# Graph attention on one core: the mask bias moves from VectorE to ScalarE, and VectorE masks ahead of its other work

### Which function is being tuned?

```python
h = jax.nn.relu(concat([x, adj @ x]) @ W1)
h = jax.nn.relu(concat([h, adj @ h]) @ W2)
x = layernorm(x + h)
# attention
S = adj + jnp.eye(n)
h = x @ W
scores = h @ U @ h.T
mask = S > 0
scores = jnp.where(mask, scores, -jnp.inf)
att = jax.nn.softmax(scores, axis=-1)
att = att * mask
x = layernorm(x + (S * att) @ h)
```

### Which lines change?

The bias of a chunk is now `Relu(1 - 2^126 * S)`, which is 1 where `S` is 0 and 0 where there is an edge; ScalarE makes it, one chunk ahead, into four buffers in place of two. `M` is scaled by 2^-90, so the scores are, and VectorE computes `(score - bias) * 2^90`, which puts about -2^90 at each masked place. In a step, ScalarE rounds a turned chunk before it makes the bias, and the copy of a bounced chunk comes behind. VectorE does the block transpose of a bounced chunk, then the mask (and maximum), and after it the low part of a turned chunk, the row sums and the row additions, which all stood ahead of the mask. `pm` loses its ninth buffer. Which chunks are bounced stays as it was.

```diff
-                    copy(M[:, :, HI, :], mP).then_inc(m_hi, 1)
+                    nc.scalar.activation(M[:, :, HI, :], mP, ACT.Copy, scale=SMALL).then_inc(m_hi, 1)
...
-        pm = sb("pm", [P, NC + 1, CH], F32)
-        bias = sb("bias", [P, 2, CH], BF16)
+        pm = sb("pm", [P, NC, CH], F32)
+        bias = sb("bias", [P, 4, CH], BF16)
...
 # ScalarE, step(k, s)
                     nc.scalar.activation(home(s, 9)[:, HI, :], turnP[:, :], ACT.Copy).then_inc(turned_hi, 1)
+                if live(k, s, -1):
+                    mask_bias(k, s, 1)
                 if not of_pe(s, DMA_PARTS) and live(k, s, DMA_PARTS):
...
+            def mask_bias(k, s, ahead):
+
+                t, a = BODY * k + s + ahead, (s + ahead) % BODY
+                if not is_static(k) or t >= 4:
+                    act.wait_ge(masked, t - 3)
+                act.wait_ge(adj_ready, t + 1)
+                nc.scalar.activation(bias[:, a % 4, :], adj[:, a, :], ACT.Relu, bias=one[:, :], scale=-STEEP)\
+                    .then_inc(bias_ready, 1)
 # VectorE
-            def mask_bias(k, s, ahead):
-
-                t, a = BODY * k + s + ahead, (s + ahead) % BODY
-                if not is_static(k) or t >= 2:
-                    dve.wait_ge(masked, t - 1)
-                dve.wait_ge(adj_ready, t + 1)
-                nc.vector.tensor_scalar(bias[:, a % 2, :], adj[:, a, :], 0.0, -BIG, ALU.is_le, ALU.mult)\
-                    .then_inc(bias_ready, 1)
-
-            def turning(k, s):
+            def turned_low(k, s):
                 if of_pe(s, 9) and live(k, s, 9):
                     dve.wait_ge(turned_hi, nth_turn(k, s, 9) + 1)
                     part = home(s, 9)
                     low(part[:, LO, :], turnP[:, :], part[:, HI, :].bitcast(F32)).then_inc(turned_lo, 1)
+
+            def turning(k, s):
                 if not of_pe(s, DMA_FLIP) and live(k, s, DMA_FLIP):
...
             def step(k, s):
                 turning(k, s)
+                if live(k, s, 0):
...
+                    nc.vector.tensor_tensor_reduce(out=pm[:, slot(s), :], in0=scoreP[s % 4][:, :], in1=bias[:, s % 4, :],
+                                                   scale=1.0 / SMALL, scalar=-2.0 * BIG, op0=ALU.subtract, op1=ALU.max,
+                                                   accum_out=mx[:, u, c:c + 1]).then_inc(masked, 1)
...
+                turned_low(k, s)
                 if s % NC == 0 and of_tile(k, s, 2):
                     row_sums(2 * k + s // NC - 2, s // NC)
                 if s % NC == 7 and of_tile(k, s, 2):
...
                     add_rows(n, r)
-                if live(k, s, 0):
...
-                    nc.vector.tensor_tensor_reduce(out=pm[:, slot(s), :], in0=scoreP[s % 4][:, :], in1=bias[:, s % 2, :],
-                                                   scale=1.0, scalar=-2.0 * BIG, op0=ALU.add, op1=ALU.max,
-                                                   accum_out=mx[:, u, c:c + 1]).then_inc(masked, 1)
...
-                if live(k, s, -1):
-                    mask_bias(k, s, 1)
```

More of the change, by code:

```diff
@@ L38 @@
 BIG = 1e30
+SMALL = 2.0 ** -90
+STEEP = 2.0 ** 126
 def is_static(v):
@@ L465, in stream @@
                     dve.wait_ge(m_hi, 1)
-                    low(M[:, :, LO, :], mP, M[:, :, HI, :]).then_inc(m_lo, 1)
+                    nc.vector.scalar_tensor_tensor(out=M[:, :, LO, :], in0=mP, scalar=SMALL,
+                                                   in1=M[:, :, HI, :].bitcast(F32), op0=ALU.mult,
+                                                   op1=ALU.subtract).then_inc(m_lo, 1)
             def sums(layer, e, f):
@@ L785, in attention @@
         veps, rstd = sb("veps_att", [P, 2, 1], F32), sb("rstd_att", [P, 2, 1], F32)
+        one = sb("one", [P, 1], F32)
         scoreP = [ps(f"scoreP{i}") for i in range(4)]
@@ L796, in attention @@
         q_done, q_hi, q_lo = sem("q_done"), sem("q_hi"), sem("q_lo")
-        adj_ready, bias_ready = sem("adj_ready"), sem("bias_ready")
+        one_ready, adj_ready, bias_ready = sem("one_ready"), sem("adj_ready"), sem("bias_ready")
         scores_done, masked, mrow_ready, nmax_ready = (sem(n) for n in
@@ L810, in slot @@
         def slot(a):
-            return NC if a == 2 * NC - 1 else a % NC
+            return a % NC
         def walk(eng, step):
@@ L1113, in late @@
                     late_high(i)
+            act.wait_ge(one_ready, 1)
+            mask_bias(0, 0, 0)
             walk(act, step)
@@ L1152, in step @@
                 turning(k, s)
+                if live(k, s, 0):
+                    t, u, c = BODY * k + s, s // NC, s % NC
+                    dve.wait_ge(scores_done, t + 1)
+                    dve.wait_ge(bias_ready, t + 1)
+                    if not is_static(k) or t >= NC:
+                        if of_pe(s, NC):
+                            dve.wait_ge(turn_done, nth_turn(k, s, NC) + 1)
+                        else:
+                            dve.wait_ge(flipped, nth_bounce(k, s, NC) + 1)
+                    if not is_static(k) or t >= 1:
+                        dve.wait_ge(masked, t)
+                    nc.vector.memset(tick[:, :], 0.0)
+                    nc.vector.tensor_tensor_reduce(out=pm[:, slot(s), :], in0=scoreP[s % 4][:, :], in1=bias[:, s % 4, :],
+                                                   scale=1.0 / SMALL, scalar=-2.0 * BIG, op0=ALU.subtract, op1=ALU.max,
+                                                   accum_out=mx[:, u, c:c + 1]).then_inc(masked, 1)
+                    if c == NC - 1:
+                        m = 2 * k + u
+                        dve.wait_ge(masked, t + 1)
+                        nc.vector.reduce_max(mrow[:, u, :], mx[:, u, :], AX.X).then_inc(mrow_ready, 1)
+                        dve.wait_ge(mrow_ready, m + 1)
+                        nc.vector.tensor_scalar_mul(nmax[:, u, :], mrow[:, u, :], -1.0).then_inc(nmax_ready, 1)
+                turned_low(k, s)
                 if s % NC == 0 and of_tile(k, s, 2):
@@ L1159, in step @@
                     add_rows(n, r)
-                if live(k, s, 0):
[L1161 to L1172, removed]
-                    nc.vector.tensor_tensor_reduce(out=pm[:, slot(s), :], in0=scoreP[s % 4][:, :], in1=bias[:, s % 2, :],
-                                                   scale=1.0, scalar=-2.0 * BIG, op0=ALU.add, op1=ALU.max,
-                                                   accum_out=mx[:, u, c:c + 1]).then_inc(masked, 1)
-                    if c == NC - 1:
-                        m = 2 * k + u
-                        dve.wait_ge(masked, t + 1)
-                        nc.vector.reduce_max(mrow[:, u, :], mx[:, u, :], AX.X).then_inc(mrow_ready, 1)
-                        dve.wait_ge(mrow_ready, m + 1)
-                        nc.vector.tensor_scalar_mul(nmax[:, u, :], mrow[:, u, :], -1.0).then_inc(nmax_ready, 1)
-                if live(k, s, -1):
-                    mask_bias(k, s, 1)
                 if s == 12 and (not is_static(k) or k + 1 < NT // 2):
@@ L1269, in late @@
                 scaled(NT - 1, 1)
-            mask_bias(0, 0, 0)
+            nc.vector.memset(one[:, :], 1.0).then_inc(one_ready, 1)
             walk(dve, step)
```

### What did one profiled run look like?

One profiled execution on the slowest core, in us unless ns is written; L12 is line 12 of the kernel. 1 busy time (PEld: TensorE's weight loads), 2 busy tenths in 40 slices (PEclk: granted clock), 3 DMA queues, 4 the chain that ended last, 5 costly groups with the idle time before them and its releaser, 6 DMA issues. The chain is left out here.

```text
span 1662.2 us, 28448 instructions
## 1 busy us (share of the span) xinstructions
PE 1613.3 (97%) x8040; PEld 1347.7 (81%) x8040; DVE 1150.7 (69%) x2483; ACT 744.2 (45%) x1439; POOL 628.0 (38%) x541
## 2 busy tenths in 40 slices
PE   8999999999999999999989999999999999999997
PEld 6888888888888888888878788887777887888875
DVE  5555454555466656666577898788898888888885
ACT  5554444454444444444324444444444444444443
POOL 0000000000000000000038787787777787787784
PEclk9999999999999999999999999999999999999999
DMA  7655555555556565656857767776767767777762
GB/s 290 218 200 188 185 191 180 192 200 190 200 188 221 211 213 177 223 211 215 304 197 225 224 211 227 230 227 216 221 204 219 225 212 221 216 223 225 231 194 67
DMA packets 217839, 349.57 MB, mean 210 GB/s; under 512 B 24000, under 2 KB 135616, under 8 KB 216896
## 3 DMA queue, kind: packets, MB, share of 16 engines
q1 hardware_dynamic: 211024, 333.28, 61.6%
q10 hardware_dynamic: 6768, 15.73, 2.5%
HBM read 280.23 MB, written 68.68 MB: 210 GB/s over the span
## 5 line engine op out<-in xcount | busy, mean ns | idle before, releaser
L436 DVE TENSOR_TENSOR adj_parts<-adj_raw,adj_parts 128x512 fp32r<-128x512 f32 x512 | 350.0, 691 | 316.2 <-ACT adj_parts L297 315.4
L297 ACT ACTIVATE adj_parts<-adj_raw 128x512 fp32r<-128x512 f32 x512 | 320.8, 631 | 393.8 <-PE aggP L574 390.6
L985 POOL TENSOR_TENSOR pm<-pm,adj 128x512 f32<-128x512 f32 x252 | 341.5, 1356 | 129.4 <-ACT pm L1070 129.4
L1296 PE MATMUL accP<-node_x,weight_parts 128*128 128x512 f32 x1008 | 372.0, 406 | 17.1 <-DVE weight_parts L1122 13.7
L285 POOL TENSOR_TENSOR rstd<-veps,neg_half 128x1 f32<-128x1 f32 x32 | 18.0, 563 | 816.8 <-DVE veps L524 816.8
L1298 PE MATMUL accP<-node_x,weight_parts 128*128 128x256 f32 x1008 | 282.7, 280 | 0.0
L990 POOL TENSOR_TENSOR weight_parts<-flip_raw,weight_parts 128x512 fp32r<-128x512 f32 x186 | 246.6, 1326 | 29.2 <-ACT weight_parts L1076 26.1
L1070 ACT ACTIVATE pm<-pm,nmax 128x512 f32<-128x512 f32 x256 | 182.3, 712 | 148.2 <-DVE nmax L1182 148.2
L1296 PEld LDWEIGHTS accP<-node_x,weight_parts 128*128 128x128 f32 x1008 | 189.4, 188 | 72.0 <-DVE weight_parts L1122 14.6
L1136 DVE TENSOR_SCALAR bias<-adj 128x512 bf16<-128x512 f32 x256 | 239.8, 937 | 4.2 <-POOLq L980 4.2
L1173 DVE CUSTOM_DVE_ANT_0 pm<-scoreP,bias 128x512 f32<-128x512 f32 x256 | 175.9, 687 | 79.6 <-PE scoreP L1281 53.0
(11 more groups left out here) (177 smaller groups left out, 2188.3 us busy)
## 6 DMA issues: line engine op xcount, KB each, us to landing
adj_raw<-adjT SPq DMA_DIRECT2D x256, 512.0 KB, 3.4
adj<-adjN SPq DMA_DIRECT2D x128, 512.0 KB, 4.0
zd<-adj SPq DMA_DIRECT2D x186, 256.0 KB, 3.1
flip_raw<-zd SPq DMA_DIRECT2D x744, 64.0 KB, 2.1
x1T<-src_parts ACTq DMA_DIRECT2D x7, 1024.0 KB, 8.3
node_h<-x1T SPq DMA_DIRECT2D x14, 512.0 KB, 6.0
src_raw<-xT SPq DMA_DIRECT2D x8, 512.0 KB, 4.8
h1T<-outT ACTq DMA_DIRECT2D x8, 512.0 KB, 3.4
```

What stands on the lines that cost most here:

```text
L297: return nc.scalar.activation(out, value, ACT.Copy)
L436: return nc.vector.tensor_tensor(out, value, high.bitcast(F32), ALU.subtract)
L985: return nc.gpsimd.tensor_tensor(pm[:, slot(a), :], pm[:, slot(a), :], adj[:, a, :], ALU.mult)
L1296: nc.tensor.matmul(acc[:, :], parts[:, HI, at], H[:, j, :, :].rearrange("p h n -> p (h n)"), start=j == 0, stop=False)
```

### What were the times without the change?

| what | value |
|---|---|
| time, median of 3 runs | 1668.27 us (1666.64 to 1668.70) |
| the profiled execution: own time, span | 1664.41 us, 1662.2 us |
| busy: PE, DVE | 1613.3 us (97%), 1150.7 us (69%) |
| busy: ACT, POOL | 744.2 us (45%), 628.0 us (38%) |
| granted TensorE clock | 0.999 |
| window 1000 to 1200 us: PE, DVE, ACT, POOL busy | 195.12, 166.25, 87.60, 155.80 us |
| window 400 to 745 us: PE, DVE, ACT busy | 345.00, 206.52, 157.72 us |
| ScalarE copy of a bounced chunk (L1076), 128x512 | x186, mean 630 ns |
| ScalarE exponential of a chunk (L1070), 128x512 | x256, mean 712 ns |
| masking (L1173), 128x512 | x256, mean 687 ns |

### What happened to the run time?

The kernel now needs 1.1% more time.

| what | before | after |
|---|---|---|
| time, median | 1667.52 us (1666.64 to 1668.70, 4 runs) | 1685.87 us (1685.51 to 1687.58, 4 runs) |
| the profiled execution's span | 1662.2 us | 1683.7 us |
| busy share: DVE, ACT | 69%, 45% | 56%, 53% |
| time over time before, 95% interval | | 1.0112 [1.0094, 1.0129] |

The changed kernel is 1.1% slower. I had forecast 1660 us, so the sign is wrong, and the time lies outside my range.

The account below looks back on a forecast made before the run. The prediction took TensorE to bound the kernel: 26 us of removable waits less 16 us kept for the low part gave about 10, taken as 8, hence 1660 us, range 1649 to 1671.

Parts of the forecast that it names:

- TensorE bounds the stage, and the bias lies in ScalarE's idle time: Attention stage: TensorE idle about 20 us in 600; bias costs ScalarE about 0.63 us a chunk, 120 us in 600, 45% busy.
- The wait for the weighted first chunk of a tile goes: At a tile's start, TensorE's 9.8 us wait in the window for the weighted first chunk should all but go.
- The low part's wait grows only from 9.6 to 12 us: TensorE's window wait for a turned chunk's low part, now behind transpose and mask, stays, perhaps growing from 9.6 to 12 us.
- about 1 us in one tile: In the shown tile the low part ends at about 1130.2, TensorE wants it near 1129.1; the wait was 0.68 us.
- the head start of 0.8 to 1.6 us: At a tile's end, masking first brings maximum, exponential, weighting and turning 0.8 to 1.6 us sooner, covering later low parts elsewhere.
- the 16 us that the forecast kept for this wait: The low part's wait over all 32 tiles, 12 x 32/24 = 16 us, subtracted from the 26 us that could be won.
- The bound of 26 us on what can be won: Attention stage: a change off TensorE can give back at most its two waits, 19.4 x 32/24 = 26 us.
- The way to the other side: Low part 1.7 us late in every tile: 54 against 26 us removed, eased by half, about 1675 us; chance of slower 0.16.

### Why was the prediction wrong?

**The main cause.** The changed kernel is 18 us slower because VectorE now makes the low part of each chunk that TensorE turned (what rounding to the high part leaves over) behind a block transpose and a mask, and the value product of that chunk, next in TensorE's program, needs it. TensorE waited 30.9 us for it in the window 900 to 1500 us, at 46 places, where the kernel before waited 9.6 us at 15. With that one call put back at the head of VectorE's step and all else of the change kept, the kernel took 1628.85 us: 57 us less than the changed one and 2.3% less than the one before.

**TensorE bounds the stage, and the bias lies in ScalarE's idle time: right.** With VectorE's whole order as before and only the bias moved (with its four buffers and the scaled scores), the kernel took 1631.35 us against 1666.41 us. ScalarE was busy for 53% of the changed kernel's run instead of 45%, and no row of TensorE's waits names it, in either kernel. The price of a bias there was estimated at 0.63 us from its copies and was 0.711 us. The Trainium skill, in "ScalarE: Activation LUTs", section "What ACT_TABLE_LOAD costs", gives about 280 ns + 0.833 ns an element for an ACTIVATE whose bias is a [128,1] operand, an estimate of 0.71 us for 512; the trace agrees (711 ns, against 630 ns for the plain copy).

**The wait for the weighted first chunk of a tile goes: right.** 9.8 us before, no row after. In the changed kernel the last chunk of one tile was masked at 1107.84, 0.06 us after its scores ended; in the kernel before it was 1.56 us at the tile whose rows I had read.

```profile
1107.39 0.39 PE L1290 MATMUL scoreP<-node_h,q 128*128 128x512 f32 x1
...
1107.84 0.69 DVE L1176 CUSTOM_DVE_ANT_0 pm<-scoreP,bias 128x512 f32<-128x512 f32 x1 [0.89 <-DVE adj L1158]
```

**The low part's wait grows only from 9.6 to 12 us: this step failed.** The forecast knew the new order and priced it at about 1 us in one tile; at that place of a tile the wait was 0.96 us. That the figure came out was partly luck: I had counted from the end of GpSimd's next weighting, and in the tile shown the transpose began at 1115.51, 1.46 us after that weighting had ended, behind VectorE's own work. And I then let the head start of 0.8 to 1.6 us from the earlier mask cover the wait in the other tiles. It can't: it was there in each of the 23 tiles of the window, 0.96 us at the least. The head start ends at the turning: the first mask of the next tile writes the buffer that TensorE turns, so VectorE idled 3.88 us in the tile shown and began that mask 0.05 us after the turning ended, and 0.04 or 0.05 us after it in 22 of the 23 tiles. From there both sides count from the same moment: TensorE needs the low part after one chunk of values and one of scores, 2.6 us later, and VectorE delivers it after mask, row sums, moments, transpose, mask and low part, 3.7 us later. An earlier start of the tile moves neither. Chunk 4 of a tile, the other one that TensorE turns and which I didn't price, waited too, 0.31 us in the tile shown and 6.6 of the 30.9 us in all.

The size fits an estimate from the rows: a bias of 0.98 us in the mean left the stretch of VectorE's queue between the turning and the low part, and a transpose of 0.70 and a mask of 0.77 us came in, 0.5 us more. The mean wait at a turned chunk rose by 0.46 us, from 9.6/48 to 30.9/47. With VectorE's order left as before and only the bias gone from it, TensorE had no wait for the low part in that window. So the 16 us that the forecast kept for this wait were wholly the price of the new order, and that price was 54.5 us.

**The bound of 26 us on what can be won was too low.** I had scaled TensorE's counted waits, 19.4 us of a window with 24 of 32 tiles. The kernel with the low part first, in which TensorE has next to no waits in that window, won 37.6 us (1666.41, the kernel before measured beside it, to 1628.85). A wait costs more than its idle time. At the wait that is counted as 0.96 us, the last score matmul started at 1116.26 and the next matmul would have followed 0.23 us later; it started at 1117.61, 1.12 us late. The first pair of matmuls then took 0.46 us where later ones take 0.35. That is 1.23 us for 0.96. Over the 256 chunks of the stage, counting the chunks of the window by its masks (200, 196, 192 and 186 in the order of the table):

| kernel | TensorE's counted waits, scaled to 256 chunks | time above 1628.85 us |
|---|---|---|
| low part first, bias on ScalarE | 0.6 x 256/200 = 0.8 us | 0 |
| low part between transpose and mask | 7.0 x 256/196 = 9.1 us | 14.5 us |
| before | 19.4 x 256/192 = 25.9 us | 37.6 us |
| the changed kernel | 30.9 x 256/186 = 42.5 us | 57.0 us |

The order of the times is that of the waits. Above the first row, each counted us of wait went with 1.4 to 1.7 us of time.

**The way to the other side** was named with 1675 us and held the right mechanism: the low part late in every tile. I gave it a chance of 0.16, since I halved its price for the head start. The changed kernel came out 11 us above it.

How the loss divides: with the low part behind the transpose but ahead of the mask the kernel took 1643.35 us. So the mask in front of it costs 42.5 us and the transpose 14.5 us. The two take about the same time on VectorE, but the first 0.7 us of delay are mostly absorbed by TensorE's other work: at chunk 0 of nearly every tile TensorE waited 0.20 or 0.31 us with the transpose alone in front, and 0.96 or 1.07 with the mask too. The second 0.77 us fall on it in full there.

### What carries over to other kernels?

When an engine's queue is reordered, list for each piece of work who waits for it and how soon, and put the one with the least slack first, however short the engine's total becomes: VectorE lost 214 us of work here and the kernel got slower, because one call of 0.69 us was placed two calls later. Before a head start is credited, look for the next point at which both sides wait for the same event; it ends there. And when a change with two parts loses, time them apart: here one part gained 35 us and the other lost 54.5.

### What did the runs show of the hardware?

- A VectorE `tensor_scalar` of 128x512 from fp32 to bf16 took from 421 to 1564 ns, 1089 in the median, in the window 900 to 1500 us of the kernel before, with GpSimd working beside it; at 1115.17 us, with GpSimd idle for most of it, it took 0.42 us, at 1131.75, amid GpSimd's work, 1.54 us. With it gone, GpSimd's weighting fell from 1356 to 1292 ns in the mean (1296 with VectorE's order left as before). The Trainium skill, in "SBUF — State Buffer", section "SBUF: two separate sides", says that VectorE's 2-port operations and GpSimd share a port pair that is held for a whole instruction. These durations agree with it, but no run here took GpSimd's work away. The same function as a ScalarE activation took 711 ns.
- TensorE in the window 1000 to 1200 us was busy for 200.00 us in the kernel with the low part first, 195.12 before and 189.46 in the changed one, all at a granted clock of 1.00. Its busy share of 98% in that window before (195.12 of 200) stood for a stage from which 37.6 us could still be won.
